# Value rows spread through HBM, and channel rotation by SBUF copies, in a two-layer transformer kernel

## The diff under test

The two parts are independent in what they compute. Value rows: vs goes to an HBM buffer value_rows in one transfer, and three transfers for each layer read it back into the partition copies of vrep, after a wait for the store. Rotation: the order of channels within the 128 partitions is changed so that the two halves of a head lie in different groups of 32 partitions; four SBUF copies of 32 partitions each swap these groups from qk_sb into qk_rot, the sign moves into the sine table, and the product on PE and its constant go away. In SP's order the copies stand between the two stores and the loads. In DVE's order the rotary work moves behind the top-2 selection of the router.

```diff
+        qk_rot = early(384)
@@ SP
-                def spread_v(l):
+                def store_v(l):
+                    sp.dma_start(value_rows[l], vs[l][0:ROWS]).then_inc(AB[l]["v_out"], 16)
+
+                def spread_v(l, n):
+                    sp.wait_ge(AB[l]["v_out"], 16 * n)
                     for h in range(3):
-                        for b in range(IPG):
-                            sp.dma_start(vrep[l][SEQ * h:SEQ * (h + 1), b],
-                                         vs[l][SEQ * b:SEQ * (b + 1)]).then_inc(AB[l]["vrep"], 16)
+                        sp.dma_start(vrep[l][SEQ * h:SEQ * (h + 1)],
+                                     value_rows[l].rearrange("(b k) d -> k b d", b=IPG)).then_inc(AB[l]["vrep"], 16)
...
                         sp.wait_ge(AB[0]["vs"], s + 1)
                         if past(s):
                             sp.wait_ge(AB[0]["vx"], s)
-                        spread_v(0)
+                        store_v(0)
                     if live(step, 2):
                         now, before_it = alone(sp, s - 1), alone(sp, s - 2)
                         sp.wait_ge(AB[1]["vs"], now)
                         if past(before_it):
                             sp.wait_ge(AB[1]["vx"], before_it)
-                        spread_v(1)
+                        store_v(1)
+                        sp.wait_ge(qk_copied, s - 1)
+                        for q in range(4):
+                            sp.dma_start(qk_rot[32 * q:32 * q + 32], qk_sb[32 * (q ^ 1):32 * (q ^ 1) + 32]).then_inc(rotated, 16)
+                    if live(step, 0):
+                        spread_v(0, s + 1)
+                    if live(step, 2):
+                        spread_v(1, now)
@@ POOL, expand_v
-                    pool.wait_ge(AB[l]["vrep"], 144 * n)
+                    pool.wait_ge(AB[l]["vrep"], 48 * n)
@@ ACT, before the copies into vs[0] and vs[1]
-                            act.wait_ge(AB[0]["vrep"], 144 * s)
+                            act.wait_ge(AB[0]["v_out"], 16 * s)
...
-                            act.wait_ge(AB[1]["vrep"], 144 * s - 288)
+                            act.wait_ge(AB[1]["v_out"], 16 * s - 32)
@@ DVE: the block "if live(step, 2)" moves behind the block of the router's top 2, with
-                        dve.wait_ge(rotated, s - 1)
-                        V.tensor_tensor(qk_sin, Lb[3][:, 0:384], sinT, ALU.mult).then_inc(by_sin, 1)
+                        dve.wait_ge(rotated, 64 * (s - 1))
+                        V.tensor_tensor(qk_sin, qk_rot, sinT, ALU.mult).then_inc(by_sin, 1)
@@ PE
-                    if live(step, 2):
-                        pe.wait_ge(qk_copied, s - 1)
-                        if live(step, 4):
-                            pe.wait_ge(h2t, nR)
-                        if live(step, 0):
-                            pe.wait_ge(AB[0]["kx"], 2 * s + 2)
-                        T.matmul(Lb[3][:, 0:384], rotm, qk_sb, start=True, stop=True).then_inc(rotated, 1)
@@ host
-    kv, part = np.arange(128) // HD, np.arange(128) % HD
+    kv, part = 4 * group + head, 8 * half + dim
```

More of the change, by code:

```diff
@@ L57, in program @@
 def program(nc, patches, tok_w, tok_b, pos, a_wqk, a_wv, a_wo, b_wqk, b_wv, b_wo, ln1, ln2, router,
-            expert_w, headmask4, headmask4b, headmask3, imagemask, window, causal, rope_cos, rope_sin, rotate,
+            expert_w, headmask4, headmask4b, headmask3, imagemask, window, causal, rope_cos, rope_sin,
             identity, lower, expert_iota, region_base, base_rows, thresholds, tile_ids, before, col_step,
@@ L67, in program @@
     routing = nc.dram_tensor("routing", [GROUPS * ROWS, 6], f32, kind="Internal").ap()
+    value_rows = [nc.dram_tensor(f"value_rows{l}", [ROWS, DIM], f32, kind="Internal").ap() for l in range(2)]
     residual = nc.dram_tensor("residual", [GROUPS * ROWS, DIM], f32, kind="Internal").ap()
@@ L101, in program @@
         S, L = [X, Y], Lb[0:2]
-        names = ("x_t", "xt", "qk", "v", "qm", "kx", "vs", "vrep", "vx", "s", "mx", "z", "e", "ri",
+        names = ("x_t", "xt", "qk", "v", "qm", "kx", "vs", "v_out", "vrep", "vx", "s", "mx", "z", "e", "ri",
                  "p_t", "pt", "o", "o0", "osel", "on", "o_t", "ot", "y")
@@ L238, in program @@
         qk_sb, qk_cos, qk_sin = early(384), early(384), early(384)
+        qk_rot = early(384)
         hm4, hm4b, hm3, imk, win, cau = early(4), early(4), early(CHUNKS * 3), early(IPG), early(7), early(SEQ)
-        cosT, sinT, rotm = early(384), early(384), early(128)
+        cosT, sinT = early(384), early(384)
         routw = early(KT, EXPERTS)
@@ L252, in program @@
         late_consts = [(wo[0], a_wo), (win[0:ROWS], window), (wqk[1], b_wqk), (wv[1], b_wv), (ln1c[:], ln1),
-                       (cosT, rope_cos), (sinT, rope_sin), (hm4b, headmask4b), (rotm, rotate), (wo[1], b_wo), (cau[0:ROWS], causal),
+                       (cosT, rope_cos), (sinT, rope_sin), (hm4b, headmask4b), (wo[1], b_wo), (cau[0:ROWS], causal),
                        (ln2w[0:ROWS], ln2), (routw, router), (rb[:], region_base),
@@ L738, in body @@
                             V.tensor_reduce(cntb[0:rows], oh[0:rows].rearrange("p k e -> p e k"), AX.X, ALU.add).then_inc(counted, 1)
+                    if live(step, 2):
+                        dve.wait_ge(rotated, 64 * (s - 1))
+                        V.tensor_tensor(qk_sin, qk_rot, sinT, ALU.mult).then_inc(by_sin, 1)
+                        dve.wait_ge(by_sin, s - 1)
+                        dve.wait_ge(by_cos, s - 1)
+                        c4, s4 = (x.rearrange("p (j t) -> p j t", j=3)[:, :, 0:ROWS] for x in (qk_cos, qk_sin))
+                        v = qm[1].rearrange("p t b r -> p t (b r)")
+                        dg = bass.AP(tensor=v.tensor, offset=v.offset,
+                                     ap=[v.ap[0], [IPG * ROWS, KT], [ROWS + SEQ, IPG], [1, SEQ]])
+                        V.tensor_tensor(kk[:], c4[:, 2], s4[:, 2], ALU.add).then_inc(kk_ready, 1)
+                        V.tensor_tensor(dg, c4[:, 0:2].rearrange("p t (b q) -> p t b q", b=IPG),
+                                        s4[:, 0:2].rearrange("p t (b q) -> p t b q", b=IPG), ALU.add).then_inc(AB[1]["qm"], 1)
                     if live(step, 3):
@@ L1397 @@
     ang = (np.arange(128) % SEQ).astype(f)[None] * inv[ch % 8][:, None]
-    rotate = np.zeros((128, 128), f)
-    for m in range(128):
-        rotate[m + 8 if m % HD < 8 else m - 8, m] = -1 if m % HD < 8 else 1
     scaled = lambda t: np.concatenate([t * f(HD ** -0.5), t * f(HD ** -0.5), t], 1)
@@ L1414 @@
         headmask4=headmask4, headmask4b=headmask4b, headmask3=headmask3, imagemask=imagemask, window=window, causal=causal,
-        rope_cos=scaled(np.cos(ang).astype(f)), rope_sin=scaled(np.sin(ang).astype(f)), rotate=rotate,
+        rope_cos=scaled(np.cos(ang).astype(f)), rope_sin=scaled(np.where(half[:, None] == 0, -1, 1) * np.sin(ang).astype(f)).astype(f),
         identity=np.eye(128, dtype=f), lower=(row[:, None] < row[None]).astype(f),
```

## The program it belongs to

```python
h = tok(x)                                             # 64 x 36 x 256
h = layernorm(h + attn(h, Wq, Wk, Wv, Wo))             # 16 heads, window mask
def _ffn(x):
    h = rmsnorm(x, ln1_w)
    q, k, v = h @ wq, h @ wk, h @ wv                   # 16 query heads, 8 key/value heads, HD = 16
    rot_half = lambda t: concatenate([-t2, t1])        # t1, t2 the halves of a head's 16 channels
    q, k = q * cos + rot_half(q) * sin, k * cos + rot_half(k) * sin
    x = x + causal_attention(q, repeat(k, 2), repeat(v, 2)) @ wo
    h = rmsnorm(x, ln2_w)
    return x + top2_of_8_experts(h)                    # width 896, silu(gate) * up
h = layernorm(h + _ffn(h))
```

## Baseline

| what | value |
|---|---|
| time, median of 3 runs | 964.9 us (963.75 to 965.4) |
| profiled execution: time / span | 961.84 us / 959.9 us |
| granted TensorE clock, mean over the span | 0.931 |
| busy share of the span: PE, DVE, POOL, ACT | 85%, 58%, 52%, 35% |
| SP issues work<-work (value copies) | 396 of 36.0 KB |

### Its profile

One profiled execution on the slowest core, in us unless ns is written; L12 is line 12 of the kernel. 1 busy time (PEld: TensorE's weight loads), 2 busy tenths in 40 slices (PEclk: granted clock), 3 DMA queues, 4 the chain that ended last, 5 costly groups with the idle time before them and its releaser, 6 DMA issues. The chain is left out here.

```text
span 959.9 us, 20114 instructions
## 1 busy us (share of the span) xinstructions
PE 815.3 (85%) x6077; PEld 747.4 (78%) x6078; DVE 559.5 (58%) x1511; ACT 334.8 (35%) x879; POOL 500.3 (52%) x409
## 2 busy tenths in 40 slices
PE   5787999999999999998750899999999999999200
PEld 4576998999899999997650799999999999999200
DVE  1454577776777767776735545554554555455366
ACT  1443565556655565555522111111111111111100
POOL 2453575666657666666644997182581700000474
PEclk9899999999999999999955899999999999999755
DMA  6115322222222222211112443322311221110243
GB/s 202 51 43 194 126 74 65 63 73 61 74 63 64 76 62 69 64 55 55 56 48 67 141 148 142 142 70 110 147 33 33 77 76 33 33 33 22 60 132 115
DMA packets 50997, 78.05 MB, mean 81 GB/s; under 512 B 11252, under 2 KB 43116, under 8 KB 49940
## 3 DMA queue, kind: packets, MB, share of 16 engines
q1 hardware_dynamic: 42432, 41.24, 14.2%
q0 software_dynamic: 6896, 35.39, 10.7%
q10 hardware_dynamic: 1636, 1.03, 0.4%
HBM read 45.84 MB, written 17.17 MB: 66 GB/s over the span
## 5 line engine op out<-in xcount | busy, mean ns | idle before, releaser
L1185 DVE CAST act_high<-L 128x512 fp32r<-128x512 f32 x86 | 53.7, 625 | 168.1 <-PE L L1313 168.1
L1067 POOL TENSOR_TENSOR w_high<-raw,nil 128x5376 fp32r<-128x5376 f32 x7 | 64.0, 9148 | 78.3 <-PE L L1291 78.3
L358 POOL TENSOR_TENSOR ot_low<-work,ot_high 128x216 fp32r<-128x216 f32 x44 | 28.4, 645 | 128.5 <-ACT ot_high L487 128.5
L1289 PE MATMUL L<-w_high,act_high 128*128 x301 | 92.1, 306 | 0.0
L347 POOL TENSOR_TENSOR work<-work 108x768 f32<-108x768 f32 x44 | 69.6, 1581 | 30.6 <-DMA work<-work 30.6
L1291 PE MATMUL L<-w_high,act_low 128*128 x301 | 85.1, 283 | 0.0
L1290 PE MATMUL L<-w_low,act_high 128*128 x301 | 85.0, 282 | 0.0
L788 PE MATMUL L<-work 128*128 128x128 f32 x616 | 80.9, 284 | 4.3 <-ACT xt_high L457 3.0
L1069 POOL TENSOR_TENSOR w_low<-raw,w_high 128x5376 fp32r<-128x5376 f32 x7 | 82.6, 11803 | 0.5
L788 PEld LDWEIGHTS L<-work 128*128 128x128 f32 x616 | 74.4, 197 | 8.9 <-ACT xt_high L457 7.3
L1116 ACT ACTIVATE sg<-Y 128x384 f32<-128x384 f32 x43 | 21.1, 491 | 148.2 <-PE Y L1291 148.2
(11 more groups left out here) (225 smaller groups left out, 2383.3 us busy)
## 6 DMA issues: line engine op xcount, KB each, us to landing
raw<-in_expert_w POOLq DMA_DIRECT2D x8, 2688.0 KB, 9.5
work<-work SPq DMA_DIRECT2D x396, 36.0 KB
work<-in_patches SPq DMA_DIRECT2D x22, 324.0 KB, 3.0
xa<-expert_rows_in SPq DMA_DIRECT2D x43, 128.0 KB, 2.0
expert_rows_out<-rr SPq DMA_DIRECT2D x22, 128.0 KB, 1.7
expert_rows_out<-hc SPq DMA_DIRECT2D x21, 128.0 KB, 1.7
residual<-res SPq DMA_DIRECT2D x22, 108.0 KB
raw<-residual POOLq DMA_DIRECT2D x1, 2304.0 KB, 10.8
```

The lines of the kernel that those rows point to most:

```text
L358: P.tensor_tensor(ot_parts[l][1][:], ot[l], ot_parts[l][0][:], ALU.subtract).then_inc(ot_low[l], 1)
L1067: P.tensor_tensor(h, raw[e % RAW][:], nil[:].to_broadcast([128, EXPERT_COLS]), ALU.add).then_inc(high_part, 1)
L1185: V.tensor_copy(high, src).then_inc(high_done, 1)
L1289: T.matmul(ps, x[0], w_high, start=start, stop=False)
```

## Timing with the edit

The edit cost 9.2% of the run time.

| | before | after |
|---|---|---|
| time, median of the timed runs | 965.0 us | 1055.5 us (1044.5 to 1059.8) |
| ratio, with its 95% interval | 1 | 1.092 (1.084 to 1.101) |
| profiled execution: time / span | 961.84 / 959.9 us | 1059.79 / 1058.1 us |
| granted clock, mean over the span | 0.931 | 0.893 |
| mean step over 14 middle steps (from patch load to patch load) | 19.9 us | 25.4 us |

The kernel became 90 us slower; the two profiled executions are 98 us apart. The starts of POOL's key expansion, one for each of the 22 groups, place it. The third is 1.8 us later than before (112.98 against 111.22). Over the next 17 steps the changed kernel loses 91.6 us, up to the 20th (541.86 against 448.53). From there to the start of the expert plan it loses another 6.0 us. The expert phase behind it takes about as long as before.

The account below looks back on a forecast made before the run. PE bounded the steady first phase before; after the change it would wait for kx[1] behind the longer SP chain, hiding the freed 0.72 us. Sum: 965 + 11.5 - 7.5, about 969 us, range 944 to 981.

Parts of the forecast that it names:

- The delay of the value rows: Steady steps, SP's chain to POOL's expansion: 1.4 us late against 0.75 slack, so about 0.6 us a step, 11 to 12 us.
- The issue of an SBUF copy: SP's queue: each rotation copy was taken to cost 0.77 us to issue, as the 18 copies did before.
- The estimate of 2.3 us to landing: Value-row loads: from the third load's start near 287.3 to vrep of layer 0 in place at about 289.6.
- The product taken off TensorE: Steady steps on PE: removing the rotation product frees 0.72 us a step, about 14 us over 20, unless something else limits.
- The early steps and the drain: Both ends of the first phase, where the nine copies were waited for: a shorter spread gives back 6 to 8 us.
- The other side: SP's queue: 32-partition copies issue in 0.4 us, the full 0.72 us a step is gained, near 946 us; chance of faster 0.41.

## Looking back

### Why the prediction was wrong

The forecast was 969 us, 944 to 981, slower at 0.53; the kernel took 1055.5 us. The direction was right, the range was missed by 74 us. The direction was not luck: with the main cause below taken out the kernel was still slower than before. But that kernel too, at 989.4 us, lies above the range.

**The main cause, which the prediction did not have.** The rotation copies reach DVE late, and that pushes one DVE multiply with two SBUF operands from 0.18 us ahead of GpSimd's value expansion to 0.21 us behind it. There it waits until three GpSimd passes are done: 3.94 us in place of 0.51. TensorE needs its result at the start of the next step, stands still for 2.63 us, and then runs at a granted clock of 0.50 (1.2 GHz) for at least six us. Two runs show this, and a third agrees. With the reciprocals in PSUM, so that the multiply had only one SBUF operand, and nothing else changed, it took 0.42 us and the kernel 989.4 us: 66 of the 90 us were gone. In the kernel before, one 0.55 us reduction ahead of the multiply put it 0.28 us behind the expansion; it took 3.90 us and the kernel 1033.4 us, 67.5 more than before, of which the reductions' own work is 12.1. With the four copies moved ahead of the wait for layer 1's value rows the order was the old one and the kernel took 955.8 us; that move also let the value rows leave earlier, so it agrees with the cause but does not single it out.

The Trainium skill, "SBUF — State Buffer", section "Who interferes with whom", says it so: "A DVE instruction with two SBUF inputs contends with a GpSimd instruction that reads SBUF", and there it is the order of issue that decides who is held up. The traces agree on both: POOL's expansion takes 1.69 us against 1.50 where it came second, DVE's multiply 3.94 against 0.43 undisturbed where it did.

The 4.4 us a step that the PSUM operand saved divide in two, read from one step of each kernel. From the end of the embedding products to the start of the scores TensorE takes 3.2 us in the changed kernel and 1.0 with the PSUM operand: 2.2 us of waiting. From there to the transposes of layer 0's probabilities it is 8.5 against 6.2: 2.3 us, with the clock at 0.50 over at least 5.4 of the 8.5 us. So the fall of the clock cost about as much as the wait.

**The delay of the value rows: there as forecast, and under-sized.** The prediction followed SP from the second value copy through store, copies and loads to the expansion on GpSimd, and put that at 6.7 us after the copy; it was 6.9 (280.92 to 287.81). It gave the loop 0.6 us a step for it. With the multiply taken out of GpSimd's way (the reciprocals in PSUM), TensorE still waited 19.6 us for the key expansion, and a middle step was 1.1 us longer than before. Not all of that is the forecast wait: of 10.8 us that TensorE was idle in six steps, 4.4 were for the key expansion, 0.7 a step, and 2.9 for another operation of GpSimd, the low half of the attention outputs. The issue of an SBUF copy was put at 0.77 us and took 0.61. The estimate of 2.3 us to landing, for which the prediction gives no row, was too short: the third load began to issue near 284.8 and GpSimd was released at 287.81, 3 us later, so the two errors cancelled.

**The step that failed.** The prediction looked for what waits on the loads. Its sum has no term for DVE, whose rotary work now stands behind a transfer, and it never asked where the rest of DVE's order goes when that work comes late; 66 of the 90 us hang on it. DVE waited 2.12 us for the copies in one steady step. The multiply, which follows the rotary work behind a selection and a reciprocal, slipped by 1.9 us against the second value copy (7.1 us after it in place of 5.2) while GpSimd's expansion slipped by 1.5. That difference of 0.4 us turned the order. The trace of the kernel before had a sign of it: layer 0's expansion took 1.69 us in the rows ahead of the forecast, and layer 1's, the same pass in the same trace, takes 1.50.

**The product taken off TensorE: over-sized.** It was put at 0.72 us a step. Even with the copies moved ahead of the wait, in the kernel of 955.8 us, only 0.3 was gained. The values product waits there for ScalarE's copy of the probabilities, which the rotation product had hidden: it starts 0.77 us behind the router's products in place of 0.31.

**The early steps and the drain: not given back in the changed kernel.** The 6 to 8 us were there in size when only the spread through HBM was made: 958.1 us, 7.8 less than before. In its profiled execution, 3.8 us faster than that before, the gain is in the early steps: the third group's key expansion starts 5.2 us ahead, and the drain, the last steps in which the pipeline runs empty, is no shorter. In the changed kernel the third key expansion starts 1.8 us later than before; the multiply is already held in these steps (3.82 us at 85.26, 4.14 at 111.53). From the 20th key expansion to the start of the expert plan it loses another 6.0 us. With the PSUM operand, where it is never held, these places are still 3.3 and 5.2 us worse than before; how that divides between the late rotation and the transfers' latencies was not tried.

**The other side.** The forecast's way to a faster kernel was a cheaper issue of the copies. What makes it faster is when they are issued: queries and keys are ready two us ahead of the value rows that SP waited for first. With the copies issued then, the kernel took 955.8 us.

### What to carry to other kernels

When a change delays an operation of VectorE, look not only at who waits for its result, but at each VectorE operation behind it that has two SBUF operands, and at what GpSimd runs at the new time; here a slip of 0.4 us cost 4.4 us a step. A pass that is 0.2 us longer than its equals was here the sign that the two engines meet. A transfer on an in-order queue leaves no earlier than the last wait ahead of it, so put each where its own input is ready, and look at the clock behind a pause of TensorE: here the slow stretch behind 2.6 us of standing still cost about as much again.

### What the runs showed of the hardware

- DVE's multiply was held not for the one GpSimd pass that came first but for three that followed without a gap, 3.87 us from the first one's start to the third one's end. The Trainium skill says in "SBUF — State Buffer", section "Summary: rules for kernel authors", that the second one to issue "fully blocks until the first finishes". That would have ended the wait 1.3 us after the multiply's start; the multiply ended after 3.94 us, 0.28 behind the third pass, and after 3.90 us in the kernel before with the later multiply. Here the measurement decides.
- In the last steps GpSimd had no third pass (the split of the patches), and there the multiply took 1.52 and 1.41 us in the changed kernel and 1.50 twice in the kernel before with the later multiply. It ended 0.28 us behind the first pass, as that sentence would have it, though the second followed without a gap and took 1.09 us in place of 0.91. So a run of passes without a gap is not enough for the long hold; what decides between the two was not tried.
- A DVE operation with one operand in PSUM and one in SBUF, at the same moment and with the same 27,648 elements, was not held at all: 0.42 us.
- An idle stretch of 2.6 us on TensorE was followed by at least six us at half clock. In the kernel with the PSUM operand TensorE waited 0.77 us at the same place and the clock stayed at 1.00 in the middle steps. In the kernel before with the later multiply TensorE waited 1.06, 0.94 and 0.95 us within six us of one step, and the granted clock was then 0.50 from 288 to 290; around the wait of the next step it stayed at 1.00.
- An SBUF to SBUF transfer took a median of 0.59 us of SP's queue with 32 rows of 1.5 KB and 0.71 with 36 rows of 1 KB; the store of 108 value rows to HBM took 0.30, and a load that brings them back to 36 partitions 0.38.
